# Units of time steps in a staged Mamba and mixture-of-experts kernel: two batches in halves, a two-part B, and half of the weighings on ScalarE

## What was changed

The pipeline's items are no longer batches but units of time steps. The first and the last batch are two units of 256 steps each, the six others one unit of 512, so there are ten units and ten rounds of scans. All operations take the unit's length. For the second half of a batch, GpSimd copies the last column of each state's scan into `carry`, from which the next scan starts, and the last seven columns of the convolution's input are copied ahead of the new ones.

```diff
+UNITS = ([(0, 0, T // 2), (0, T // 2, T // 2)] + [(b, 0, T) for b in range(1, NB - 1)]
+         + [(NB - 1, 0, T // 2), (NB - 1, T // 2, T // 2)])
+NU = len(UNITS)
+FIRST_ROUND, ROUNDS = -2, NU + 3
+def length(b):
+    return UNITS[b][2]
+def blocks(b):
+    return UNITS[b][2] // P
+def goes_on(b):
+    return b < NU and UNITS[b][1] > 0
+def starts_over(b):
+    return b >= 1 and goes_on(b - 1) and not goes_on(b)
...
-                        nc.vector.tensor_tensor_scan(hs[:, n % R_H, :], dA[:, n, :], B_bank(scan, n)[:, :], 0.0,
+                        nc.vector.tensor_tensor_scan(hs[:, n % R_H, 0:length(scan)], dA[:, n, 0:length(scan)],
+                                                     wide(B_bank(scan, n), scan),
+                                                     carry[:, n:n + 1] if goes_on(scan) else 0.0,
...
+                        if goes_on(scan + 1):
+                            nc.gpsimd.tensor_copy(carry[:, n:n + 1], hs[:, n % R_H, length(scan) - 1:length(scan)])
...
+                        if goes_on(norms):
+                            at = length(norms - 1)
+                            nc.scalar.activation(xnT[0][:, 0:KC - 1], xnT[0][:, at:at + KC - 1].bitcast(FP32), ACT.Copy).then_inc(halohi_done, 1)
```

```diff
-        bc = sb("bc", [BCP, 2 * T], BF16)
+        bc = sb("bc", [BCR, 2 * T], FP32R)
...
-                    if front is not None and n == 10:
-                        act.wait_ge(resid_done, front + 1)
-                        nc.scalar.activation(midp[64:96, :], resid[64:96, :], ACT.Copy).then_inc(midp_done, 1)
-                        nc.scalar.activation(bc[32:64, front % 2 * T:front % 2 * T + T], resid[32:64, :], ACT.Copy).then_inc(bc_done, 1)
...
-                    if n == 11 and front is not None:
-                        dve.wait_ge(midp_done, front + 1)
-                        nc.vector.tensor_tensor(bc[64:96, front % 2 * T:front % 2 * T + T], resid[64:96, :], midp[64:96, :],
-                                                ALU.subtract).then_inc(bc_done, 1)
```

```diff
+        ACT_WEIGHS = (0, 2, 4, 6)
...
+            def weigh(b, e):
+                act.wait_ge(eout_mm, b * NE + e + 1)
+                if e == 0:
+                    act.wait_ge(cw_done, b + 1)
+                if b * NE + e >= 2:
+                    act.wait_ge(acc_done, b * NE + e - 1)
+                w = weights(b)
+                for j in range(blocks(b)):
+                    last = nc.scalar.activation(tok(ym[:, e % 2, :], j), tok(pO, j), ACT.Copy,
+                                                scale=w[:, j * NE + e:j * NE + e + 1])
+                last.then_inc(ym_done, 1)
...
                     for b, e in experts_at(WEIGH_AT, n, st):
-                        weigh(b, e)
+                        if e not in ACT_WEIGHS:
+                            weigh(b, e)
...
-                        nc.vector.tensor_scalar(of(delta, front), expd[:, :], 1.0, None, ALU.add).then_inc(onepd_done, 1)
...
+                        nc.scalar.activation(of(delta, front), wide(expd, front), ACT.Copy, bias=1.0).then_inc(onepd_done, 1)
```

More of the change, by code:

```diff
@@ L203, in mamba_moe, with of, xu, wide @@
         crows = nc.dram_tensor("crows", (2, NS, T), FP32, kind="Internal").ap()
-        def of(t, b, n=T):
-            at = b % (t.shape[1] // n) * n
-            return t[:, at:at + n]
+        def of(t, b):
+            at = b % (t.shape[1] // T) * T
+            return t[:, at:at + length(b)]
+        def xu(b):
+            at = UNITS[b][0] * T + UNITS[b][1]
+            return xs[:, at:at + length(b)]
+        def wide(t, b):
+            return t[:, 0:length(b)]
+        def weights(b):
+            at = b % NB * NT * NE
+            return cw[:, at:at + blocks(b) * NE]
         def tok(ap, j):
@@ L325, in wait_bank, with transposes @@
                         return
-            def transpose4(dst, src, done):
-                for j in range(NT):
+            def transposes(b, dst, src, done):
+                for j in range(blocks(b)):
                     last = nc.tensor.transpose(tok(dst, j), tok(src, j), ident[:, :])
@@ L369, in product @@
                             pe.wait_ge(xnlo_done, b + 1)
-                        last = nc.tensor.matmul(pg[:, :], convw[w][:, part, :], xnT[a][:, part:part + T],
+                        last = nc.tensor.matmul(wide(pg, b), convw[w][:, part, :], xnT[a][:, part:part + length(b)],
                                                 start=(part == 0 and k == 0), stop=(part == KC - 1 and k == 2))
@@ L377, in product @@
                     for k, (w, a) in enumerate(((0, 0), (1, 0), (0, 1))):
-                        last = nc.tensor.matmul(pg[:, :], zw[w][:, :], xnT[a][:, KC - 1:], start=(k == 0), stop=(k == 2))
+                        last = nc.tensor.matmul(wide(pg, b), zw[w][:, :], xnT[a][:, KC - 1:KC - 1 + length(b)], start=(k == 0), stop=(k == 2))
                     last.then_inc(z_mm, 1)
                 elif name == "bc":
-                    nc.tensor.matmul(pg[0:BCP, :], xbcw[:, :], of(xc, b), start=True, stop=True).then_inc(bc_mm, 1)
+                    nc.tensor.matmul(pg[0:BCR, 0:length(b)], xbcw[:, 0:BCR], of(xc, b), start=True, stop=True).then_inc(bc_mm, 1)
                 elif name == "delta":
                     pe.wait_ge(xc_done, b + 1)
-                    nc.tensor.matmul(pg[:, :], deltaw[:, :], of(xc, b), start=True, stop=True).then_inc(delta_mm, 1)
+                    nc.tensor.matmul(wide(pg, b), deltaw[:, :], of(xc, b), start=True, stop=True).then_inc(delta_mm, 1)
                 elif name == "ffn":
+                    if part >= blocks(b):
+                        return
                     if part == 0:
@@ L390, in product @@
                                                 start=(k == 0), stop=(k == HF - 1))
-                    if part == NT - 1:
+                    if part == blocks(b) - 1:
                         last.then_inc(ffn_mm, 1)
@@ L601, in body @@
                         act.wait_ge(t2_mm, middle + 1)
-                        normalise(3, middle, xn2, of(xs, middle))
+                        normalise(3, middle, xn2, xu(middle))
             rounds(body)
@@ L727, in body @@
                         dve.wait_ge(x1_done, middle + 1)
-                        statistics(2, middle, x1)
+                        statistics(2, middle, wide(x1, middle))
                     if norms is not None and n == 4:
@@ L900, in body @@
                         pool.wait_ge(xnhi_done, norms + 1)
-                        nc.gpsimd.tensor_tensor(xnT[1][:, KC - 1:], xn1[:, :], xnT[0][:, KC - 1:].bitcast(FP32),
+                        if goes_on(norms):
+                            at = length(norms - 1)
+                            nc.gpsimd.tensor_copy(xnT[1][:, 0:KC - 1], xnT[1][:, at:at + KC - 1].bitcast(FP32)).then_inc(halolo_done, 1)
+                            pool.wait_ge(halolo_done, sum(goes_on(k) for k in range(norms + 1)))
+                        if starts_over(norms):
+                            pool.wait_ge(conv_mm, norms)
+                            for part in xnT:
+                                nc.gpsimd.memset(part[:, 0:KC - 1].bitcast(FP32), 0.0)
+                        top = KC - 1 + length(norms)
+                        nc.gpsimd.tensor_tensor(xnT[1][:, KC - 1:top], wide(xn1, norms), xnT[0][:, KC - 1:top].bitcast(FP32),
                                                 ALU.subtract).then_inc(xnlo_done, 1)
```

206 lines of the change are left out of this document (113 added, 93 removed).

## The computation

```python
x = x + _L0_attn_ref(_layernorm(x), ...)     # x: (8, 512, 128)
x = x + _L0_ffn_ref(_layernorm(x), ...)
# _mamba, with D_INNER = 128 channels and D_STATE = 16 states
xc = silu(sum(xp[:, k:k + T, :] * conv_w[:, k] for k in range(8)) + conv_b)   # causal, 7 steps of history
dbl = einsum('btd,ed->bte', xc, x_proj_w)    # dt (8), Bmat (16), Cmat (16)
delta = softplus(einsum('btr,dr->btd', dt, dt_proj_w) + dt_proj_b)
dA = exp(delta[..., None] * A);  dBx = delta[..., None] * Bmat * xc[..., None]
h = h * dA_t + dBx_t;  y = einsum('bdn,bn->bd', h, C_t)                       # scan over time, h starts at 0
y = (y + xc * D_param) * silu(z)
# feed-forward: relu(ln(x) @ w1 + b1) @ w2 + b2
# experts: softmax router, the best two of eight, cw (tokens, 8) their weights
h = silu(einsum('td,edf->etf', flat, w1))    # 8 experts, 256 hidden
y = einsum('etf,efd->etd', h, w2)
out = einsum('etd,te->td', y, cw)
```

## Where the time went without the edit

| what | value |
|---|---|
| time, median of 3 runs | 566.99 us (565.48 to 568.11) |
| profiled execution, its time | 566.37 us |
| profiled execution, its span | 564.4 us |
| TensorE (PE) matmul busy | 438.7 us, 78% |
| VectorE (DVE) busy | 432.0 us, 77% |
| ScalarE (ACT) busy | 359.5 us, 64% |
| GpSimd (POOL) busy | 395.6 us, 70% |
| first and last scan of a state begin at | 44.3 and 476.1 us |

### Profiler output for the unedited kernel

The page is one execution under the profiler, slowest core; times in us unless marked ns, Lnnn a source line. Parts: engine busy times, 40 slices in busy tenths (PEclk is TensorE's granted clock), DMA queues, the critical chain, the costliest instruction groups (busy, mean ns, idle before and its releaser), DMA issues.

```text
span 564.4 us, 7305 instructions
## 1 busy us (share of the span) xinstructions
PE 438.7 (78%) x2362; PEld 338.8 (60%) x2362; DVE 432.0 (77%) x725; ACT 359.5 (64%) x593; POOL 395.6 (70%) x381
## 2 busy tenths in 40 slices
PE   1736355666579988888898888888995898699895
PEld 1423034234458766677677765767684767579795
DVE  2168978896989799979987999889998997442221
ACT  5497771858398939783998489656773762463441
POOL 4254893786498969796889687968796886542333
PEclk9957557679689989998999999999898899799899
DMA  8470275055405630546044603551356233000000
GB/s 217 186 300 1 49 177 224 2 135 150 163 1 134 167 150 4 147 103 218 0 100 127 242 2 78 139 206 48 64 134 216 75 75 75 2 19 1 2 18 20
DMA packets 14886, 58.85 MB, mean 104 GB/s; under 512 B 1904, under 2 KB 7040, under 8 KB 8448
## 3 DMA queue, kind: packets, MB, share of 16 engines
q1 hardware_dynamic: 12544, 41.60, 20.2%
q0 software_dynamic: 2304, 16.78, 14.7%
HBM read 39.24 MB, written 2.36 MB: 74 GB/s over the span
## 4 chain that ended last, share of the span: by engine, by line
POOL 38%; PE 20%; issue 18%; DVE 10%; DMA 8%; ACT 4%; POOLq 0%; DVEq 0%; ACTq 0%
POOL hC L851 17%; DMA hC<-hC 8%; PE pO L428 7%; POOL xs L841 6%; PE pH L418 5%; POOL rstd L831 3%; DVE hs L738 3%; PE pG L370 3%; POOL delta L892 2%; PE pG L397 1%; DVE pBC L638 1%; POOL reld L888 1%; PE pG L389 1%; POOL xs L866 1%; POOL hC L859 1%
## 5 line engine op out<-in xcount | busy, mean ns | idle before, releaser
L851 POOL TENSOR_TENSOR hC<-hs,hC 128x512 f32<-128x512 f32 x128 | 171.0, 1361 | 61.1 <-DVE hs L738 60.6
L738 DVE TENSOR_TENSOR_SCAN hs<-dA,pBC 128x512 f32<-128x512 f32 x128 | 154.6, 1208 | 0.2
L428 PEld LDWEIGHTS pO<-m2w,hm 128*128 128x128 f32 x1024 | 128.3, 199 | 14.3 <-issue 11.1
L428 PE MATMUL pO<-m2w,hm 128*128 128x128 f32 x1024 | 130.0, 282 | 1.6 <-DVE ym L715 1.0
L418 PE MATMUL pH<-x3T,m1wp 128*128 128x512 f32 x384 | 113.9, 434 | 13.2 <-ACT hm L583 13.2
L841 POOL TENSOR_TENSOR xs<-xs,ym 128x512 f32<-128x512 f32 x64 | 86.9, 1358 | 45.8 <-DVE ym L715 45.8
L400 PE MATMUL pBC<-bc,sel 96*128 96x512 bf16 x128 | 55.8, 438 | 58.4 <-DVE hs L738 58.4
L583 ACT ACTIVATE hm<-pH 128x512 f32<-128x512 f32 x128 | 71.3, 594 | 39.0 <-PE pH L418 36.7
L418 PEld LDWEIGHTS pH<-x3T,m1wp 128*128 128x128 f32 x384 | 72.6, 198 | 35.0 <-ACT hm L583 16.2
L638 DVE TENSOR_TENSOR pBC<-u,pBC 128x512 f32<-128x512 f32 x128 | 87.4, 683 | 7.7 <-PE pBC L400 7.5
L715 DVE TENSOR_TENSOR ym<-pO,cw 128x512 f32<-128x512 f32 x64 | 43.3, 676 | 55.0 <-PE pO L428 54.8
(11 more groups left out here) (96 smaller groups left out, 621.0 us busy)
## 6 DMA issues: line engine op xcount, KB each, us to landing
hC<-crows SPq DMA_DIRECT2D x32, 1024.0 KB, 4.6
hC<-hC POOLq DMA_DIRECT2D x16, 1024.0 KB, 7.0
out<-xs SPq DMA_DIRECT2D x8, 256.0 KB, 4.0
hid<-in_moe_w SPq DMA_DIRECT2D x1, 1024.0 KB, 6.2
m2w<-in_moe_w SPq DMA_DIRECT2D x1, 1024.0 KB, 8.2
ym<-in_conv_rows SPq DMA_DIRECT2D x1, 512.0 KB
xs<-in_x SPq DMA_DIRECT2D x1, 256.0 KB, 2.9
f1w<-in_w1T SPq DMA_DIRECT2D x1, 256.0 KB, 4.6
```

Source lines behind the costliest of these rows:

```text
L428: last = nc.tensor.matmul(tok(pO, j), hm[:, (e % 2) * FE + f, j * P:(j + 1) * P], m2w[:, e, f, :], start=(f == 0), stop=(f == FE - 1))
L738: nc.vector.tensor_tensor_scan(hs[:, n % R_H, :], dA[:, n, :], B_bank(scan, n)[:, :], 0.0, ALU.mult, ALU.add).then_inc(scan_done, 1)
L851: nc.gpsimd.tensor_tensor(hC[:, n, :], hs[:, n % R_H, :], hC[:, n, :], ALU.mult).then_inc(hC_done, 1)
```

## Forecast, written ahead of the run

The prediction took VectorE to bound full rounds: 567 us less 23 from five rounds and less 4 net from the last batch and drain gave 540, stated as 541 us, range 521 to 562 us.

## On the chip

The kernel now needs 1.6% more time.

The changed kernel takes 575.36 us (median of 4 runs, 573.19 to 577.65) against 566.24 us for the kernel before (4 runs, 564.55 to 568.11) on the same chip: a ratio of 1.0156, 95% interval 1.0118 to 1.0194. It is slower. The profiled execution has a span of 573.9 us, where that of before had 564.4.

The account below looks back on a forecast made before the run.

Parts of the forecast that it names:

- the fill: Time before the first scan, on half a batch: 44.3 us was to become about 35.
- The mis-sized term: Batch 0 in two rounds, estimated at 28 and 32 us where one took about 51; no gain with the fill.
- The step that failed: Full rounds: VectorE sets the pace, so 4.6 us shed per batch returns fully in five rounds, about 23 us.
- a gain of 0.8 us a round: VectorE's work per batch: dropping the third part of B was to save 0.79 us.
- the drain: End of the kernel, with a half batch in each stage: 87.4 us was to become 52, 35 less.
- the last batch's rounds: Last batch's scan: one round of about 45 us was to become two of 41 and 35, 31 more.
- The strongest way to the other side: ScalarE waits for expert products and paces full rounds; added rounds outweigh the ends: about 577 us; slower had chance 0.11.
- ScalarE's pieces: Four weighings on ScalarE as sixteen 128x128 pieces, 0.488 us each, 7.8 us per batch.

## Looking back

### Why the prediction was wrong

**The main cause of the loss is the first batch in halves.** With all batches whole the rest of the change took 567.65 us, level with the kernel before (ratio 1.0003, 0.9971 to 1.0036); with only the first batch in halves 576.99 us, 1.0194. In the trace of the changed kernel the fill became 11.4 us shorter (9 forecast), but the batch's two half rounds took 68.3 us where one took 43.3. That makes up the loss against the kernel before. The forecast missed by more: its terms add up to 27 us of gain, and the spans show 9.5 us of loss. Of the 36.5 us between them, 16 are the first batch's rounds, 15 the full rounds and 7 the last batch's rounds; fill and drain make up the rest.

**The mis-sized term.** The prediction set the two half rounds at 28 + 32 us and the old round at about 51 us, a cost of 9; it is 25. Half of the 16 us of error is in the old round, for which the prediction named no row and which took 43.3 us in the trace, half in the half rounds, which took 32.0 and 36.3. A round has costs of its own: with every batch in halves the kernel took 670.78 us, its rounds in the middle 36 to 38 us where a whole batch's takes about 57. The accumulating DMAs, the first suspect, are not it: with those of the first batch cut to 32 columns the time stayed at 576.95 us. Which of the others weighs most in the first two rounds was not separated: ScalarE's table loads, short instructions on GpSimd, the relay from engine to engine, or the front's products on TensorE at a granted clock of 0.57 and 0.67.

**The step that failed: VectorE sets the pace of a full round.** The prediction read that from its 54.0 of 58.4 us busy, and let the 4.6 us that it sheds come back in full in five rounds, 23 us. In the trace of the changed kernel six rounds gave back 7.8 us, and even that is not shown to be VectorE's: with the moves to ScalarE alone the same six rounds took 340.0 us against 340.4 before, and the whole kernel gained 1.4 us (0.9975, 0.9945 to 1.0006). Two things were missed. First, VectorE was busy but coupled to GpSimd, which had 48.7 of 58.4 us in the same round and stood on 38% of the chain that ended last, where VectorE had 10%. The profile of the kernel before showed it:

```profile
POOL 38%; PE 20%; issue 18%; DVE 10%; DMA 8%; ACT 4%; POOLq 0%; DVEq 0%; ACTq 0%
```

Three operations taken off GpSimd and put on VectorE brought nothing alone (1.0004, 0.9967 to 1.0042) and the moves brought nothing alone, but the two together brought 1.0% (560.29 us, 0.9896), though VectorE was then as busy as at the start. Whether TensorE, 199 of 231 us busy in four rounds, also held them was not tested. Second, part of VectorE's busy time looks like waiting: one of its operations lasted 5.07 us, until a run of GpSimd's instructions ended, when a DMA issue was moved so that the two met. With the moves alone VectorE was 9.4 us less busy in four rounds, and its waits grew by about as much: that for the DMA that GpSimd issues went from 6.9 to 14.3 us.

**The two-part B is a loss, not a gain of 0.8 us a round.** Alone it took 571.36 us (1.0076, 1.0041 to 1.0110). It takes work off VectorE and ScalarE, but its 128 products, which stand between VectorE's scans, load fp32r weights, 0.187 us against 0.100 us, and last longer, 0.509 us against 0.402; VectorE's waits for them grew from 0.4 to 6.9 us in four rounds. The prediction had no term for TensorE here.

**Of the last batch in halves the drain went as forecast, the rounds did not.** The drain became 34.8 us shorter (35 forecast); the two rounds take 38.4 us more than the one did (31 forecast), so that in the changed kernel's trace the two add up to a loss of 3.6 us, not to a gain of 4. Against the same kernel with whole batches it brought 3.0 us. TensorE, 45.5 of 47.3 us busy in the first of the two rounds, has the experts of whole batches to do there, so that a shorter drain is mostly paid for beforehand. With three bf16 parts for B it brought 8.0 us beside the moves (557.27 against 565.32), 4.9 with three operations moved from GpSimd to VectorE as well (555.38 against 560.29), and 3.6 with the accumulating DMAs issued one state earlier (562.43 against 565.98).

**The strongest way to the other side named almost the right time, 577 us, for a reason that is half wrong.** It had ScalarE pace the rounds, and the added rounds cost more than the ends return. The second was right. The first is not shown: ScalarE was busy 45.4 of 60.5 us in a full round, and with all weighings back on VectorE the changed kernel took 579.47 us, not less. ScalarE's pieces took 0.379 us each, not 0.488. That the number came out near is luck in this part.

A kernel that keeps the moves, takes three bf16 parts for B, halves only the last batch and gives three operations from GpSimd to VectorE took 555.38 us (0.9775, 0.9717 to 0.9833). Two more operations given over undid it (569.76 us), and the last batch in 384 and 128 steps took 560.64 us.

### What to carry to other kernels

A high busy share names a candidate for the pace, not the pace: look whether the chain that ended last runs through that engine, and expect that two engines near their limit may have to be relieved together. Before a stage is cut in halves, read from the trace what its round costs now and how much of that is per instruction, per table load or per relay; a shorter fill or drain is worth only what exceeds the price of the added rounds. Where the end is full of one engine's work, shortening the last dependent piece returns little.

### What the runs showed of the hardware

- An operation of VectorE that reads and writes SBUF can lengthen while GpSimd works without a gap: 5.07 us for one whose mean in three full rounds of the kernel before was 1.137 us. The profile counts it as busy. The weighings, which read a bank that TensorE writes, kept 0.67 us. Issuing a DMA from GpSimd one state earlier, which moved such a run onto VectorE's operation, cost 11 us of the whole kernel (577.69 against 566.52 us).
- Loading 128 columns of fp32r weights (on 64 partitions) took 0.187 us, of bf16 (on 96) 0.100 us, in the same place of the kernel. The Trainium skill, "TensorE: Matmul & The Clock Gate", section "LDWEIGHTS (loading the stationary operand)", puts the time by the columns alone, 128 / 1.2 = 107 ns (an estimate by that page): the bf16 row agrees, the fp32r row doesn't.
- Halving the columns of an operation took off less than half: a GpSimd product went from 1.361 to 0.781 us.
